# Own tiles first and attention by quads of heads, in a macaron layer on eight cores

**Trace summary.** One profiled execution on the slowest core, in us unless ns is written; L12 is line 12 of the kernel. 1 busy time (PEld: TensorE's weight loads), 2 busy tenths in 40 slices (PEclk: granted clock), 3 DMA queues, 4 the chain that ended last, 5 costly groups with the idle time before them and its releaser, 6 DMA issues.

```text
span 68.1 us, 1692 instructions; the slowest of 8 cores (65.1 to 68.1 us)
## 1 busy us (share of the span) xinstructions
PE 59.3 (87%) x629; PEld 33.8 (50%) x629; DVE 42.0 (62%) x186; ACT 31.0 (45%) x87; POOL 13.5 (20%) x28
## 2 busy tenths in 40 slices
PE   5962299999779899999989999999999989999660
PEld 2221235444637284765565554556565645556350
DVE  0040757449897784559963476394990588989710
ACT  0710032405324166857596957848464243136210
POOL 5030143456709408002500000000030000300000
PEclk9999755579999999999999999999999999999999
DMA  0937940000000000000000000000000000000011
GB/s 0 131 47 168 385 143 0 0 0 0 0 5 0 0 0 0 10 0 0 0 10 0 5 0 10 0 0 0 10 0 0 10 0 5 0 0 0 0 39 39
DMA packets 1448, 1.72 MB, mean 25 GB/s; under 512 B 160, under 2 KB 1056, under 8 KB 1440
## 3 DMA queue, kind: packets, MB, share of 16 engines
q1 hardware_dynamic: 1152, 1.28, 6.5%
q10 hardware_dynamic: 288, 0.34, 2.9%
HBM read 1.49 MB, written 0.13 MB: 24 GB/s over the span
## 4 chain that ended last, share of the span: by engine, by line
PE 47%; DVE 19%; issue 12%; DMA 9%; POOL 5%; ACT 3%; SPq 1%; DVEq 0%; POOLq 0%; ACTq 0%
DMA x<-in_x 9%; PE psum L860 7%; PE psum L848 6%; PE psum L750 5%; PE psum L876 5%; PE psum L881 5%; PE psum L755 3%; PE psum L770 3%; PE psum L742 2%; PE psum L776 2%; DVE f_sc L436 2%; DVE f_h L464 2%; PE psum L764 2%; DVE f_v L450 2%; DVE n_bnst L379 2%
## 5 line engine op out<-in xcount | busy, mean ns | idle before, releaser
L689 ACT ACTIVATE a_pr<-a_sc,a_mx 128x192 f32<-128x192 f32 x32 | 12.7, 447 | 7.2 <-DVE a_mx L548 7.0
L548 DVE CUSTOM_DVE_ANT_0 a_sc<-psum,bands 128x192 f32<-128x192 f32 x32 | 10.1, 353 | 8.3 <-PE psum L848 8.3
L328 POOL TENSOR_TENSOR n_rstd<-n_ve,mhalf 128x1 f32<-128x1 f32 x8 | 4.4, 555 | 35.7 <-DVE n_ve L387 35.7
L776 PE MATMUL psum<-const-bfloat16-1.0 128*128 128x512 bf16 (+1 forms) x35 | 10.3, 411 | 0.8 <-PEq L1033 0.8
L848 PE MATMUL psum<-k,qm 32*64 32x192 f32 x128 | 8.9, 346 | 0.2 <-ACT f_hT L646 0.2
L860 PE MATMUL psum<-small,a_pr 128*128 128x128 f32 x48 | 8.6, 289 | 0.0
L750 PE MATMUL psum<-w,f_xnT 128*128 128x512 f32 (+1 forms) x12 | 7.2, 692 | 0.0
L860 PEld LDWEIGHTS psum<-small,a_pr 128*128 128x128 f32 x48 | 5.0, 140 | 3.3 <-issue 1.4
L755 PE MATMUL psum<-w,f_xnT 128*128 128x512 f32 (+1 forms) x12 | 6.4, 618 | 0.0
L770 PE MATMUL psum<-w,f_hT 128*128 128x128 f32 x40 | 5.6, 284 | 0.5 <-ACT f_hT L646 0.3
L646 ACT ACTIVATE f_hT<-psum 128x256 f32<-128x256 f32 x10 | 3.4, 387 | 5.2 <-PE psum L764 5.2
(11 more groups left out here) (65 smaller groups left out, 83.6 us busy)
## 6 DMA issues: line engine op xcount, KB each, us to landing
w<-in_w SPq DMA_DIRECT2D x1, 515.5 KB, 7.8
w<-in_w ACTq DMA_DIRECT2D x1, 256.0 KB, 6.8
w<-in_w SPq DMA_DIRECT2D x1, 256.0 KB, 6.9
x<-in_x SPq DMA_DIRECT2D x1, 128.0 KB, 6.0
out<-x SPq DMA_DIRECT2D x2, 64.0 KB, 1.6
bands<-in_bands SPq DMA_DIRECT2D x1, 96.0 KB, 7.6
small<-in_small ACTq DMA_DIRECT2D x1, 72.0 KB, 2.9
x<-in_x SPq DMA_DIRECT2D x1, 64.0 KB, 2.7
```

The lines of the kernel that those rows point to most:

```text
L548: nc.vector.tensor_tensor_reduce(out=a.sc[:, pair, e * KEYS:(e + 1) * KEYS], in0=a.score[pair % 2][e][:, 0:KEYS], in1=m.bands[:, head // H ...
L689: nc.scalar.activation(a.pr[:, pair, e * KEYS:(e + 1) * KEYS], a.sc[:, pair, e * KEYS:(e + 1) * KEYS], ACT.Exp, bias=a.mx[:, head:head + 1 ...
L776: nc.tensor.matmul(m.idle_ps[bank][:, 0:columns], nc.const_aps.tensor(1.0, [P, P], BF16), nc.const_aps.tensor(1.0, [P, columns], BF16), st ...
```

**Old kernel.**

- time, median of 3 runs: 69.9 us (69.37 to 71.15)
- span of the slowest core in the profile: 68.1 us (cores: 65.1 to 68.1)
- PE / DVE / ACT / POOL busy: 59.3 / 42.0 / 31.0 / 13.5 us
- chain that ended last: PE 47%, DVE 19%, issue 12%, DMA 9%
- granted PE clock, cores 0 to 7: 0.974 0.949 0.998 1.000 1.000 0.950 0.950 1.000
- mask and maximum of one head, L548: mean 353 ns, x32
- exponential of one head, L689: mean 447 ns, x32
- x (OUTER and HALO), 128 KB: 6.0 us from issue to landing

**Computes.**

```python
x = x + 0.5 * ffn(layernorm(x))        # 8 experts, top 2 of 8 by softmax, hidden width 64 each
x = x + attention(layernorm(x))        # 16 heads of 8, local: |i - j| <= 64
x = x + 0.5 * ffn(layernorm(x))        # the same FFN weights

def ffn(x):
    scores = softmax(x @ gate_w)
    scale = the two largest scores, 0 elsewhere              # [T, 8]
    xs = scale.T[:, :, None] * x[None, :, :]
    h = silu(einsum('etd,edh->eth', xs, w1)) * einsum('etd,edh->eth', xs, w3)
    return einsum('eth,ehd->etd', h, w2).sum(axis=0)
```

**Patch.**

- Loads: both own tiles of x come in one 128 KB transfer, HALO in one of 64 KB behind it; w1, w3 and w are cut into halves over the queues of SyncE and ScalarE; the identity is made on GpSimd instead of loaded.
- Stage 1: the own tiles are normed and routed together (one VectorE instruction for both in the small steps). The hidden product is regrouped: GpSimd scales u a second time (uu), VectorE forms g = (th + 1) uu and multiplies it by the raw second product. TensorE projects the own tiles first; HALO's up3 comes behind the own tiles' hidden transposes.
- The last product of HALO's hidden values, its transposes and its down projection move behind the first quads' scores.
- Attention: a step is a quad of heads in four row groups and four PSUM banks, where a pair had two and two; the four banks are used again by the next quad. The copies of the units' outputs move from ScalarE to VectorE. The order of columns in the value products and of the heads in the weights is changed to fit.

```diff
...
-    a.score = [[bank[0], bank[1]], [bank[2], bank[3]]]
-    a.pT_ps = [bank[5][:, 0:3 * P], bank[4][:, 0:3 * P]]
+    j.k_ps = [bank[i][:, 0:P] for i in (0, 1, 7)]
+    j.v_ps = [bank[5][:, 0:6 * BLOCK], bank[7][:, P:P + 4 * BLOCK]]
+    m.idle_ps = [bank[7], bank[3], bank[6]]
+
+    a.score = [bank[0], bank[1], bank[2], bank[3]]
+    a.pT_ps = [bank[4][:, 0:3 * P], bank[5][:, 0:3 * P]]
...
 def sync_program(nc, sp, d, m, j, a, f2):
-    sp.dma_start(m.x0[:, INNER], d.x[:, INNER]).then_inc(m.in_x, 16)
-    sp.dma_start(m.x0[:, OUTER:], d.x[:, OUTER:]).then_inc(m.in_x_rest, 16)
-    sp.dma_start(m.w3, d.w13[:, EH:]).then_inc(m.in_w3, 16)
-    sp.dma_start(m.w[:], d.w).then_inc(m.in_w, 16)
+    sp.dma_start(m.x0[:, INNER:HALO], d.x[:, INNER:HALO]).then_inc(m.in_x, 16)
+    sp.dma_start(m.x0[:, HALO], d.x[:, HALO]).then_inc(m.in_x_rest, 16)
+    sp.dma_start(m.w1[:, LOWER], d.w13[:, LOWER]).then_inc(m.in_w1, 16)
+    sp.dma_start(m.w3[:, LOWER], d.w13[:, EH:EH + EH // 2]).then_inc(m.in_w3, 16)
+    sp.dma_start(m.w[:, 0:EH], d.w[:, 0:EH]).then_inc(m.in_w2, 16)
     sp.dma_start(m.bands[:], d.bands).then_inc(m.in_bands, 16)
...
+    def scaled_twice(f, t):
+        pool.wait_ge(f.s_u, t + 1)
+        nc.gpsimd.tensor_tensor(f.uu[:, t, :].rearrange("p (e f) -> p e f", e=E),
+                                f.u[:, t, :].rearrange("p (e f) -> p e f", e=E),
+                                f.sc[:, t, :].unsqueeze(2).broadcast_to([P, E, FH]), ALU.mult).then_inc(f.s_uu, 1)
...
+    nc.gpsimd.memset(m.ident, 1.0).then_inc(m.ones_set, 1)
+    pool.wait_ge(m.ones_set, 1)
+    nc.gpsimd.affine_select(m.ident, m.ident, [[-1, P]], ALU.is_equal, 0.0, base=0, channel_multiplier=1
+                            ).then_inc(m.ident_set, 1)
+    nc.gpsimd.memset(m.mhalf[:], -0.5).then_inc(m.mhalf_set, 1)
+    nc.gpsimd.memset(j.v[:], 1.0).then_inc(j.s_ones, 1)
+
     pool.wait_ge(m.mhalf_set, 1)
-    for t in range(TILES):
-        rstd(n1, t)
-    marked(n1, f1, OUTER)
-    uv(f1, INNER)
+    pool.wait_ge(n1.s_ve, OWN_TILES)
+    nc.gpsimd.tensor_tensor(n1.rstd[:, INNER:HALO, 0], n1.ve[:, INNER:HALO, 0], m.mhalf[:], ALU.pow
+                            ).then_inc(n1.s_rstd, OWN_TILES)
+    rstd(n1, HALO)
...
+    def added(f, t):
+        dve.wait_ge(f.s_th, t + 1)
+        dve.wait_ge(f.s_uu, t + 1)
+        nc.vector.scalar_tensor_tensor(f.g[:, t, :], f.th[:, t, :], 1.0, f.uu[:, t, :], ALU.add, ALU.mult
+                                       ).then_inc(f.s_g, 1)
+
+    def hidden_from(f, t):
+        dve.wait_ge(f.s_g, t + 1)
+        dve.wait_ge(f.s_b, t + 1)
+        for half in (LOWER, UPPER):
+            nc.vector.tensor_tensor(f.h[:, t, half], f.b[t][:, half], f.g[:, t, half], ALU.mult).then_inc(f.s_h, 1)
...
+    def own_marked(n, f):
+        shape = [P, OWN_TILES, 2, E]
+        dve.wait_ge(f.s_topi, OWN_TILES)
+        nc.vector.tensor_tensor(f.each[:, own], m.iota.unsqueeze(1).unsqueeze(1).broadcast_to(shape),
+                                f.topi[:, own, 0:2].unsqueeze(3).broadcast_to(shape), ALU.is_equal
+                                ).then_inc(f.s_each[INNER], 1)
+        dve.wait_ge(f.s_each[INNER], 1)
+        nc.vector.tensor_tensor(f.both[:, own, :], f.each[:, own, 0, :], f.each[:, own, 1, :], ALU.add
+                                ).then_inc(f.s_both, 1)
+        dve.wait_ge(f.s_both, 1)
+        nc.vector.tensor_tensor(f.hot[:, own, :], f.both[:, own, :], n.rstd[:, own, :].broadcast_to([P, OWN_TILES, E]),
+                                ALU.mult).then_inc(f.s_hot[INNER], 1)
...
     dve.wait_ge(m.in_x, 16)
     stats(n1, m.x0, INNER)
+    stats(n1, m.x0, OUTER)
     moments(n1, INNER)
+    moments(n1, OUTER)
     centred(n1, m.x0, INNER)
-    variance(n1, INNER)
+    centred(n1, m.x0, OUTER)
+    own_variances(n1)
...
+    own_marked(n1, f1)
+    own_quotients(f1)
+    scales(f1, INNER, INNER)
     gated(f1, INNER)
-    quotient(f1, OUTER)
-    linear(f1, INNER)
-    scales(f1, OUTER)
+    scales(f1, OUTER, INNER)
+    gated(f1, OUTER)
     largest(f1, HALO)
-    gated(f1, OUTER)
     shift(n1, f1, HALO)
     places(f1, HALO)
-    linear(f1, OUTER)
-    hidden(f1, INNER)
+    added(f1, INNER)
+    hidden_from(f1, INNER)
     quotient(f1, HALO)
-    scales(f1, HALO)
+    added(f1, OUTER)
+    hidden_from(f1, OUTER)
+    scales(f1, HALO, HALO)
+    second_stats(INNER)
     gated(f1, HALO)
-    hidden(f1, OUTER)
-    linear(f1, HALO)
-    second_stats(INNER)
+    normalised(n2, m.x1, INNER)
     second_stats(OUTER)
-    normalised(n2, m.x1, INNER)
+    added(f1, HALO)
     normalised(n2, m.x1, OUTER)
...
+    for quad in range(QUADS):
+        extremes(quad)
+        if quad == 0:
+            hidden_from(f1, HALO)
+        if quad == 2:
+            normalised(n2, m.x1, HALO)
+        if quad >= 1:
+            pair_transposed(2 * quad - 2)
+        if quad == 1:
             second_stats(HALO)
-        if pair == 4:
-            normalised(n2, m.x1, HALO)
-        if pair == 8:
-            outputs(0)
-        if pair == 12:
-            outputs(1)
-        if pair == 14:
+        if quad in (3, 5):
+            unit_outputs((quad - 3) // 2)
+        if quad in (4, 6):
+            outputs((quad - 4) // 2)
...
-    act.dma_start(m.w1, d.w13[:, 0:EH]).then_inc(m.in_w1, 16)
+    act.dma_start(m.w1[:, UPPER], d.w13[:, UPPER]).then_inc(m.in_w1, 16)
+    act.dma_start(m.w3[:, UPPER], d.w13[:, EH + EH // 2:]).then_inc(m.in_w3, 16)
+    act.dma_start(m.w[:, EH:], d.w[:, EH:]).then_inc(m.in_wa, 16)
+    act.dma_start(m.bo[:], d.bo.partition_broadcast(P)).then_inc(m.in_bo, 16)
...
+    for quad in range(QUADS):
+        exponential(2 * quad)
+        if quad == 0:
+            values(slice(EVEN, ODD[OUTER]), slice(0, P), 0, 0)
+        else:
+            pair_transposed(2 * quad - 1)
+        exponential(2 * quad + 1)
+        if quad == 0:
+            hidden_transposed(f1, HALO)
...
+    transpose(n1, INNER)
+    transpose(n1, OUTER)
     pe.wait_ge(m.in_small, 16)
-    transpose(n1, INNER)
-    idle(4, 0, 128)
     logits(n1, f1, INNER)
-    transpose(n1, OUTER)
-    pe.wait_ge(m.in_w1, 16)
+    logits(n1, f1, OUTER)
+    transpose(n1, HALO)
+    idle(IDLE_LOAD, 0)
+    pe.wait_ge(m.in_w1, 32)
     up(f1, INNER)
-    logits(n1, f1, OUTER)
-    pe.wait_ge(m.in_w3, 16)
-    up3(f1, INNER)
-    transpose(n1, HALO)
     up(f1, OUTER)
     logits(n1, f1, HALO)
+    pe.wait_ge(m.in_w3, 32)
+    up3(f1, INNER)
     up3(f1, OUTER)
     up(f1, HALO)
-    pe.wait_ge(f1.s_ex, 1)
-    up3(f1, HALO)
     hidden_transposes(f1, INNER)
-    pe.wait_ge(m.in_w, 16)
+    pe.wait_ge(m.in_w2, 16)
     down(f1, INNER)
     hidden_transposes(f1, OUTER)
+    pe.wait_ge(f1.s_ex, TILES)
+    up3(f1, HALO)
     down(f1, OUTER)
...
-    def scores(pair):
-        t, member, groups = pair * 2 // H, pair % GROUP, pair // GROUP % 2 * 2
+    def scores(quad):
+        t, member = quad * QUAD // H, quad % GROUP
         pe.wait_ge(j.s_qm[t], (2 * member // GROUP + 1, 1)[t])
-        if pair >= 2:
-            pe.wait_ge(a.s_max, 2 * (pair - 1))
-        elif pair == 1:
-            pe.wait_ge(f1.s_hT, 2 * TILES)
-        for e in range(2):
-            rows = slice((groups + e) * ROWS, (groups + e + 1) * ROWS)
+        if quad >= 1:
+            pe.wait_ge(a.s_max, QUAD * quad)
+        for i in range(QUAD):
+            rows = slice(i * ROWS, (i + 1) * ROWS)
             for b in range(2):
                 block = slice(b * BLOCK, (b + 1) * BLOCK)
-                last = nc.tensor.matmul(a.score[pair % 2][e][block, 0:KEYS], j.qm[rows, t, member, block],
+                last = nc.tensor.matmul(a.score[i][block, 0:KEYS], j.qm[rows, t, member, block],
                                         j.k[rows, t, b].rearrange("c n k -> c (n k)"), start=True, stop=True)
         last.then_inc(a.s_score, 1)
...
-                                 start=True, stop=False)
+                                 start=(b == 0), stop=False, skip_group_check=True)
...
+    project_keys(INNER)
+    project_queries(INNER)
+    idle(3, 1)
     transpose(n2, OUTER)
...
     scores(0)
+    pe.wait_ge(j.s_q, 1)
+    project_own_values()
     scores(1)
-    project_own_values()
-    for pair in range(2, PAIRS):
-        if pair == H // 2:
+    hidden_transposes(f1, HALO)
+    quad_transposes(0)
+    down(f1, HALO)
+    scores(2)
+    quad_transposes(1)
+    values(0)
+    scores(3)
+    transpose(n2, HALO)
+    quad_transposes(2)
+    values(1)
+    project_halo()
+    for quad in range(4, QUADS):
+        if quad == 4:
             pe.wait_ge(j.s_k, 4)
             pe.wait_ge(j.s_k_shared, 1)
-        scores(pair)
-        if pair >= 5 and pair % 2 == 1 and pair < PAIRS - 1:
-            values((pair - 5) // 2)
-        pair_transposes(pair - 2)
-        if pair == 2:
-            down(f1, HALO)
-        if pair == 5:
-            transpose(n2, HALO)
-        if pair == 6:
-            project_halo()
-        if pair == 8:
+        scores(quad)
+        quad_transposes(quad - 1)
```

(230 more changed lines are left out.)

39 lines of the change are left out of this document (19 added, 20 removed).

**Outcome.** The edit saved 5.1% of the run time.

The changed kernel takes 65.96 us (median of 4 runs, 65.30 to 66.27) against 69.95 before (median of 4, 69.37 to 71.15): a ratio of 0.949, 95% interval 0.941 to 0.956. The slowest core's span went from 68.1 us (core 5) to 64.6 us (core 7).

A forecast was written before the change was run, and what follows sets the result against it. Bounds: x's landing and TensorE's FFN chain before attention, TensorE within it. 69.9 - 4.3 (front) - 0.7 (attention) = 64.9, rounded up to 65.2 us for new waits; 8 times in 10 between 62.9 and 68.0.

The forecast's parts named there:

- Both own tiles early: Front: with both own tiles in the first 128 KB, OUTER starts at about 4.5 us instead of 7.20.
- First scores 4.3 us earlier: Front, up to attention: the first scores come near 21.5 us instead of 25.76, about 4.3 us earlier.
- OUTER's first scaling: Front: OUTER's first scaling, at 14.69 us before, should come near 10.5.
- the clock: Front, TensorE from 10 to 15 us: the low clock, 0.56 of full, shrinks or goes, worth up to 2.2 us.
- the stretch from OUTER's hidden values to the first scores: End of the front: this chain is unchanged in kind and still takes 6.7 us.
- Attention, net -0.7: Attention: quads in four row groups save 2.9 us of TensorE, of which net 0.7 us reaches the kernel.
- half of it comes through: Attention: with TensorE (2.5 us a quad) and ScalarE (2.3) nearly balanced, half of the 2.9 us saved shows.
- the fill, the single set of banks and HALO's work: First quads of attention: deeper fill, one set of banks and HALO work moved in give most of the gain back.
- Second FFN unchanged: Stretch after attention: the second FFN is unchanged, with no gain or loss.
- rounded up by 0.3: Whole kernel: the sum of 64.9 us was rounded up to 65.2 for new waits.
- The counter-case: Attention: TensorE waits for four maxima, 4.8 us over eight steps, plus late w1 0.8: 71.2 us; slower by over 2% 0.04.

**Why the prediction was right in its time and wrong in three of its terms.**

The forecast was 65.2 us (62.9 to 68.0); measured were 65.96. The kernel gained 4.0 us; on the slowest core of the profile the spans give -2.0 us up to the first scores, -2.5 in attention and +1.0 in the second FFN. Two causes are shown. The new loads: with the loads alone put back the kernel took 70.2 us, no faster than before, and the first scores began at 28.0 us on the slowest core instead of 23.7. And attention by quads: with pairs put back attention took 28.8 us instead of 25.3, and the kernel 68.1. The loads are the condition of the gain: on late tiles the new order of the lists brings nothing. With the old loads the first scores came 19.1 us behind OUTER's statistics (median core), before the change 18.4; as the trace reads, because VectorE's list takes both tiles together and then waits for the later one. What the regrouped hidden product and the own products ahead of HALO's are worth by themselves was not tried.

1. **Both own tiles early.** Said: with both in the first transfer, VectorE has them at about 4.5 us. It had them at 3.24, where OUTER before came at 7.20. Right, and the main step of the front.

2. **First scores 4.3 us earlier.** Wrong in size: 2.0 on the slowest core, 2.8 by the median core. OUTER's first scaling was forecast at 10.5 us and came at 12.19, OUTER's hidden values at 14.5 and came at 16.04; behind them another 1.0 us went. Three things were mis-sized or missing.

First, the landing of w1: the first FFN product began at 8.78 us on the slowest core, behind 1.26 us of waiting, and at 7.06 on the best. Secondly the clock, whose low spell the forecast let shrink or go, for up to 2.2 us: on the slowest core the granted clock was 0.50 of full from 10 to 12 us, which is the lower level, 1.2 of 2.4 GHz, and 0.74 over 10 to 15, where it had been 0.56. The first four product instructions took 3.37 us there and 1.88 on the best core, which had no wait. These two together set the spread: that core had its first scores at 20.7 us, 3.0 ahead of the slowest. The Trainium skill ("TensorE: Matmul & The Clock Gate", Part 1) ties a lowered clock to a spell in which TensorE had too little to do; on the slowest core the trace agrees as to the order, idle first and slow products behind, while on another core the same four took 2.88 us with no such wait ahead of them. So how much of the slow spell hangs on w1 stays open.

Thirdly, the stretch from OUTER's hidden values to the first scores, which the forecast took over unchanged (6.7 us), grew to 23.73 - 16.04 = 7.7, the same on the best core. OUTER's residual addition comes 3.42 us behind the hidden values instead of 2.58: HALO's product with w3 (1.02 us) now stands ahead of OUTER's down projection, and HALO's scaling (0.69 us) in VectorE's list. GpSimd's inverse deviation of OUTER takes 1.09 us instead of 0.58. The rest of the way got 0.3 shorter. The changed kernel (core 7), then the one before (core 5):

```profile
17.47 1.02 PE L810 MATMUL psum<-w,f_xnT 128*128 128x512 f32 x2
...
18.60 0.69 DVE L468 TENSOR_TENSOR f_u<-psum,f_sc 128x512 f32<-128x512 f32 x1 [0.34 <-issue]
...
19.46 0.28 DVE L496 SCALAR_TENSOR_TENSOR x<-psum,x 128x128 f32<-128x128 f32 x1
```

```profile
21.65 0.29 DVE L473 SCALAR_TENSOR_TENSOR x<-psum,x 128x128 f32<-128x128 f32 x1 [0.29 <-PE psum L770]
...
22.75 0.58 POOL L328 TENSOR_TENSOR n_rstd<-n_ve,mhalf 128x1 f32<-128x1 f32 x1 [0.36 <-DVE n_ve L387]
```

That these places are the cause is read from the trace and was not tried.

3. **Attention, net -0.7.** Wrong in size, -2.5. Said: scores in four row groups at once save 0.36 us a quad, 2.9 us of TensorE; half of it comes through, and the fill, the single set of banks and HALO's work eat most of that. Four row groups at once were the right mechanism: a quad's scores take 0.51 us instead of 0.96; in two row groups they took 0.81 and attention 1.6 us more. The Trainium skill ("TensorE: Matmul & The Clock Gate", Part 3) says that small products in different row groups of the array run at the same time; this trace agrees, with 16 instructions over four row groups in 0.51 us where two row groups need 0.81. What failed: the forecast put the changed order of the value products at nothing. It takes them from 0.92 to 0.68 us a quad, and put back alone it cost 1.5 us of attention. The six transposes, not named either, went from 0.96 to 0.81. In all a quad saves 0.84 us of TensorE, 6.7 over eight and not 2.9, and attention by quads was 3.4 us shorter than by pairs: half came through, as forecast, of more than twice as much. And HALO's work cost 1.0 us of it, not most of it. TensorE's two new waits, 0.56 and 1.34 us, did appear, at the end of attention and not in every step.

4. **Second FFN unchanged.** Wrong, +1.0 us: the copy of the last unit's outputs went from ScalarE to VectorE's list behind the routing steps, and the outputs' transposes, the projection and OUTER's whole last FFN wait for it. The forecast gave this move no price. With that copy back on ScalarE the stretch took 14.5 us again, and the kernel 64.3 us, of which this copy explains 1.0 us.

The terms missed by +2.3, -1.8 and +1.0 us; they sum to 1.5. The forecast had rounded up by 0.3, and the measured time fell by 0.5 more than the profiled spans did, which leaves the 0.8 us of the miss. That it was so small is in part luck: too much promised by the front and nothing charged for the copy were set off by too little promised by attention. The counter-case (TensorE waiting 0.6 us for the maxima in each of eight steps) did not come: in the whole of attention it waited 1.0 us for them.

**What to carry to other kernels.**

Work routed jointly for two tiles is gated by the later tile: first put both into one leading transfer, then join the steps. Where small products use different row counts, try them grouped by shape, and fill all four row groups. A copy moved to relieve an engine is to be priced by its place in the other engine's list, not by its duration: 0.42 us of copying cost 1.0.

**What the hardware showed.**

- The first transfer in a queue landed soon at either size, on the slowest core 64 KB in 2.7 us and 128 KB in 2.4. 128 KB of x second in the queue, beside 256 KB of w1 in the other one, took 6.0 (by core 4.4 to 6.3) and, with the old loads in the new kernel, 7.0 (4.7 to 7.0). The second transfer of the new loads (64 KB, beside halves of 128 KB) took 4.0 (2.5 to 4.1). The Trainium skill ("DMA: Bandwidth & Descriptors", Queues, rings and completion order) says that a DMA engine takes turns between the queues, a packet at a time; the times are in line with that, and no run separates packet size from bytes waiting.
- The same 32 instructions of the value products take 0.91 us in four groups of alternating shape and 0.68 in two, about 0.11 us for each change of group. Whether the shape costs it or the shorter distance between products that add to the same PSUM columns is not separated.
- The recorded clock does not show every slow spell: in the kernel before, cores 3, 4 and 7 are recorded at 1.000 throughout, yet their first two 512-column product instructions took 1.92 us, as on the cores recorded lower, and 1.02 us later on.
- GpSimd's inverse deviation of a 128x1 tile took 0.57 us alone and 1.09 beside VectorE's forming of g from two tiles in SBUF, which began at 20.55 us (the same 0.57 and 1.09 on all eight cores; not tried apart):

```profile
18.35 0.57 POOL L339 TENSOR_TENSOR n_rstd<-n_ve,mhalf 128x1 f32<-128x1 f32 x1 [2.17 <-DVE n_ve L410]
...
20.55 0.69 DVE L501 SCALAR_TENSOR_TENSOR f_g<-f_th,f_uu 128x512 f32<-128x512 f32 x1
20.56 1.09 POOL L339 TENSOR_TENSOR n_rstd<-n_ve,mhalf 128x1 f32<-128x1 f32 x1
```
